# Reordering the first stages of a graph and mixture-of-experts kernel, and letting its experts gather and scatter their own rows

**Profile.** The page is one execution under the profiler, slowest core; times in us unless marked ns, Lnnn a source line. Parts: engine busy times, 40 slices in busy tenths (PEclk is TensorE's granted clock), DMA queues, the critical chain, the costliest instruction groups (busy, mean ns, idle before and its releaser), DMA issues. The chain is left out here.

```text
span 5890.3 us, 78278 instructions
## 1 busy us (share of the span) xinstructions
PE 3832.4 (65%) x15820; PEld 3000.5 (51%) x15821; DVE 2080.5 (35%) x5322; ACT 1910.4 (32%) x4743; POOL 2996.7 (51%) x2623
## 2 busy tenths in 40 slices
PE   2666666666586089999435555666755566665798
PEld 1555555555475068888333444454534444544665
DVE  4444444555365211111242222223522222226433
ACT  1222222222243022222133333333533333336432
POOL 1888888888600600000327777777077777760000
PEclk9777788888795599999777788888877878886699
DMA  6666666666640255555223333333133333330000
GB/s 211 89 88 89 88 88 88 88 88 88 123 187 0 89 203 184 187 187 183 83 82 101 102 102 101 102 101 96 42 102 102 102 102 102 102 93 0 14 20 20
DMA packets 381616, 591.93 MB, mean 100 GB/s; under 512 B 62834, under 2 KB 304283, under 8 KB 379748
## 3 DMA queue, kind: packets, MB, share of 16 engines
q0 software_dynamic: 198960, 354.71, 29.3%
q1 hardware_dynamic: 176086, 230.08, 11.8%
q10 hardware_dynamic: 6510, 6.47, 0.3%
HBM read 405.49 MB, written 186.09 MB: 100 GB/s over the span
## 5 line engine op out<-in xcount | busy, mean ns | idle before, releaser
L631 POOL DMA_INDIRECT T<-h_rows,segment_sum_idx x1568 | 1538.4, 981 | 680.7 <-issue 395.4
L667 PE MATMUL bank<-T 128*128 128x256 f32 x3904 | 1237.0, 480 | 807.1 <-PEq L66 806.7
L667 PEld LDWEIGHTS bank<-T 128*128 128x128 f32 x3904 | 914.8, 243 | 1128.9 <-issue 968.2
L419 POOL DMA_INDIRECT node_sums<-T,scattered_sum_idx x784 | 1216.8, 1552 | 309.8 <-issue 219.0
L647 ACT ACTIVATE T<-T,segment_sum_edge 128x256 f32<-128x256 f32 x1568 | 668.0, 496 | 1169.7 <-DMA T<-h_rows,segment_sum_idx 1169.7
L484 PE MATMUL bank<-X,T 128*128 x1952 | 624.4, 477 | 88.2 <-PEq L66 85.5
L478 PE MATMUL bank<-T 128*128 128x128 f32 x1952 | 352.1, 337 | 448.8 <-PEq L66 448.8
L694 DVE TENSOR_TENSOR A<-A,bank 128x256 f32 x488 | 204.9, 420 | 1101.6 <-DVEq L66 1101.3
L484 PEld LDWEIGHTS bank<-X,T 128*128 128x128 f32 x1952 | 458.5, 247 | 184.0 <-issue 108.8
L478 PEld LDWEIGHTS bank<-T 128*128 128x128 f32 x1952 | 310.7, 239 | 462.4 <-issue 457.5
L1687 POOL DMA_INDIRECT T<-ys_rows,combine_ring x100 | 99.0, 990 | 846.5 <-ACT combine_ring L1698 816.3
(11 more groups left out here) (266 smaller groups left out, 4526.8 us busy)
## 6 DMA issues: line engine op xcount, KB each, us to landing
T<-in_L_ffn_W SPq DMA_DIRECT2D x52, 1024.0 KB
A<-in_L_ffn_W SPq DMA_DIRECT2D x52, 1024.0 KB, 7.4
T<-src_lanes SPq DMA_DIRECT2D x196, 128.0 KB, 3.2
T<-h_rows,segment_sum_idx POOLq DMA_INDIRECT x1568, 2.7
node_sums<-A POOLq DMA_DIRECT2D x3, 6528.0 KB, 33.9
A<-node_sums SPq DMA_DIRECT2D x36, 512.0 KB, 5.3
xs_rows<-A SPq DMA_DIRECT2D x1, 14848.0 KB, 38.6
T<-xs_rows SPq DMA_DIRECT2D x52, 256.0 KB, 2.7
```

Of the source, the lines that this page charges most:

```text
L419: pool.indirect_dma_start(c.sum_dram[at % COPIES], bass.IndirectOffsetOnAxis(ap=idx[:, h % LR, j:j + 1], axis=0), msg[:, h % LR * G + j, : ...
L631: pool.indirect_dma_start(msg[:, h * G + j, :], None, c.h_dram, bass.IndirectOffsetOnAxis(ap=idx[:, h, j:j + 1], axis=0)).then_inc(landed[ ...
L667: mm = pe.matmul(acc[s][:, 0:D], hot[:, s, j, :], msg[:, h * G + j, :], start=(j == 0), stop=(j == G - 1))
```

**Starting point.**

- median of 3 runs: 5890.41 us (5883.26 to 5895.05)
- the profiled execution's own time: 5892.06 us
- its span, first to last instruction: 5890.3 us
- TensorE clock granted, mean: 0.819 of full speed
- busy: PE / POOL / DVE / ACT: 65% / 51% / 35% / 32% of the span

**Reference program.**

```
ln = _layernorm
# block 1: graph sum, two dense layers with batch norm
a = ln(x)
h = (1 + eps) * a + segment_sum(edge_weight * a[src], dst)
h = bn_relu(bn_relu(h @ W1 + b1) @ W2 + b2);   x = x + h
# block 2: 8 experts, the best two of each token
t = ln(x);  p1, p2, e1, e2 = top2(softmax(t @ Wr + br))
y_e = gelu((ln(t) * g_e + b_e) @ W1_e + b1_e) @ W2_e + b2_e
x = x + (p1 * y_e1 + p2 * y_e2) / (p1 + p2)
# block 3: twice  relu(. @ w1 + b1), segment_sum over edges, @ w2, batch norms
# block 4: shared MLP and 4 small experts;  x = x + result
```

**Change tried.** First stages: SP asks for the first parts of all three edge lists at once and then for the rest; x comes after them, in pieces (32 tiles on ACT's queue, which wait until SP has asked for all edges, 16 on POOL's). The statistics of x, the parameters, their records and the zeros of the node sums move from `prepare` into `scattered_sum`: parameters and zeros stand first on SP's queue there, the statistics follow `ahead_of` of the first group on DVE, and the records come after SP's last list of src.

Experts: `norm_product` no longer fills anything. `router` no longer scatters rows: ACT norms the 50 tiles into A, SP writes them to `xn_rows` in token order, and DVE and PE make, by 100 products of a matrix of lanes with a matrix of columns, a list with the token row of each slot. In `expert_ffn` POOL gathers a tile's rows from `xn_rows` by that list and scatters the results to `y2_rows`, which holds two rows per token, one for each rank. `combine_message` then takes the place of `combine` and the first `message_rows`: it loads both ranks in five contiguous parts, adds them into X, takes the statistics of a part, and norms, turns and multiplies its blocks; the bias comes in through a product with a row of ones.

The first group's matrices (L498 to L509) now come before the statistics, which stood in `prepare` behind the lists. The diff, cut to its core:

```diff
 prepare, SP
             for i in order:
+                sp.dma_start(raw[i][0:GR, 0:GE], a[names[i]][0:GR * GE].rearrange("(r e) -> r e", e=GE)).then_inc(edges_in[i], 16)
+            for n, i in enumerate(order):
                 e = a[names[i]]
-                sp.dma_start(raw[i][0:GR, 0:GE], e[0:GR * GE].rearrange("(r e) -> r e", e=GE)).then_inc(edges_in[i], 16)
+                sp.wait_ge(pads, n + 1)
                 sp.dma_start(raw[i][0:full - GR, GE:2 * GE],
...
+            sp.sem_inc(edges_asked, 1)
...
 prepare, ACT and POOL
+            act.wait_ge(edges_asked, 1)
+            for lo in range(0, X_POOL, 8):
+                load_x(act, lo, lo + 8, lo // 16)
...
+            for lo in range(X_POOL, FULL, 4):
+                load_x(pool, lo, lo + 4, 2)
+            pool.memset(c.zeros, 0.0).then_inc(blank, 1)
...
-            for k in range(COPIES):
-                pool.dma_start(c.sum_dram[k].rearrange("(p n r) d -> p n (r d)", p=P, r=ZERO // D),
...
 scattered_sum, SP
+            for k in range(COPIES):
+                sp.dma_start(c.sum_dram[k].rearrange("(p n r) d -> p n (r d)", p=P, r=ZERO // D),
+                             c.zeros[:, None, :].to_broadcast([P, SUM_ROWS * D // P // ZERO, ZERO])).then_inc(c.blanked[k], 16)
             for h in range(LR, UN):
                 lane(0, h)
...
 scattered_sum, ACT and PE
+            act.wait_ge(mean_ready[0], 1)
+            centre(act, early)
+            act.wait_ge(mean_ready[1], 1)
+            centre(act, late_act)
+            root(act, go, done, c.rstd)
...
+            in_order(pe, ahead_of, now, lambda: pe.wait_ge(centred, NB))
...
 router, ACT, PE and DVE
+                for t in range(NB):
+                    ins = act.activation(c.A[:, t, :], c.X[:, t, :], ACT.Identity,
+                                         bias=shift2[:, t:t + 1], scale=scale2[:, t:t + 1])
...
+                for q in range(n2 // HB):
+                    r = q % HR
+                    take(pe, hot_ready[r])
+                    for u in range(HB):
+                        n = q * HB + u
+                        mm = pe.matmul(c.ps[6][:, 0:COLS], hot_slot[r][:, u, :], hot_tile[r][:, u, :],
+                                       start=(n == 0), stop=(n == n2 - 1))
...
+            for q in range(n2 // HB):
...
+                tt(hot_slot[r], c.iota[:][:, None, :].to_broadcast([P, HB, P]), bcast(both(lane)[:, at], P), ALU.is_equal)
+                for u in range(HB):
+                    n = q * HB + u
+                    ins = ts(hot_tile[r][:, u, :], tiles[:], both(column)[:, n:n + 1], both(value)[:, n:n + 1], ALU.is_equal, ALU.mult)
...
-            with dve.Fori(1, NB // SLOTS) as q:
-                for s in range(SLOTS):
-                    dve.wait_ge(scattered[s], q * 32)
-                    send(q * SLOTS + s, s)
...
 expert_ffn, POOL
+            for s in range(SLOTS):
+                gather(s)
+            last = last_step(pool)
+            with pool.Fori(0, last) as q:
+                for s in range(SLOTS):
+                    scatter(s)
+                    gather(s)
+                    pool.wait_ge(y_out[s], q * 32 + 32)
+                    pool.sem_inc(y_free[s], 1)
...
 combine_message (new), DVE, PE
+    PARTS = ((0, 6), (6, 16), (16, 26), (26, 38), (38, 50))
...
+            for n, (lo, hi) in enumerate(PARTS):
+                r = n % 2
+                take(dve, y_in[r], 32)
+                for k in range(2):
+                    for t in range(lo, hi):
+                        ins = dve.scalar_tensor_tensor(c.X[:, t, :], y[r][:, k, (t - lo) * D:(t - lo + 1) * D], c.pick[:, t, k:k + 1],
+                                                       c.X[:, t, :], ALU.mult, ALU.add)
+                    chain(dve, ins, v)
...
+                for t in range(lo, hi):
+                    stat_tile(dve, c, t)
...
+                finish_stats(dve, go, done, c, v, slice(lo, hi))
...
+                for q in range(2):
+                    at = out[s][:, q * D:(q + 1) * D]
+                    pe.matmul(at, one[:], bias[:], start=True, stop=False)
+                    for k in range(KD):
+                        mm = pe.matmul(at, col[s][:, k, q * P:(q + 1) * P], w[:, k, :], start=False, stop=(k == KD - 1))
...
 combine_message (new), ACT: the order of a block's three steps
+            for j in range(NJ):
+                if j + 2 < NJ:
+                    normed(j + 2)
+                if j + 1 < NJ:
+                    turn_copy(j + 1)
+                relu(j)
```

More of the change, by code:

```diff
@@ L368, in run, with centre @@
         added = [sem(f"added{n}") for n in range(NS)]
+        par_in, par_turned, cols, record_out = sem("par_in"), sem("par_turned"), sem("cols"), sem("record_out")
+        scaled = sem("scaled")
+        go, done, mean_ready, centred = sem("go"), sem("done"), pair(sem, "mean_ready"), sem("centred")
+        early, late = range(0, FULL // 2), range(FULL // 2, NB)
+        late_act = late[-10:]
+        def centre(act, tiles):
+            for t in tiles:
+                act.activation(c.X[:, t, :], c.X[:, t, :], ACT.Identity, bias=minus_mean[:, t:t + 1]).then_inc(centred, 1)
         def tiles_of(eng, g):
@@ L550, in _, with means, statistics @@
                 dve.sem_inc(same_free[r], 1)
-            in_order(dve, ahead_of, now)
+            def means(tiles, n):
+                at = slice(tiles[0], tiles[-1] + 1)
+                for t in tiles:
+                    stat_tile(dve, c, t)
+                dve.drain().then_inc(v, 1)
+                take(dve, v)
+                chain(dve, tt(minus_mean[:, at], c.st[:, at, 1], c.st[:, at, 4], ALU.add), v)
+                chain(dve, ts(minus_mean[:, at], minus_mean[:, at], -0.5, None, ALU.mult), v)
+                dve.sem_inc(mean_ready[n], 1)
+            def statistics():
+                for part, n in ((0, 2), (1, X_POOL // 8 - 2), (2, (FULL - X_POOL) // 4), (3, 1)):
+                    dve.wait_ge(c.x_in[part], 16 * n)
+                    if part == 1:
+                        means(early, 0)
+                means(late, 1)
+                for t in late:
+                    if t not in late_act:
+                        ts(c.X[:, t, :], c.X[:, t, :], minus_mean[:, t:t + 1], None, ALU.add).then_inc(centred, 1)
+                finish_stats(dve, go, done, c, v)
+                dve.sem_inc(scaled, 1)
+                dve.wait_ge(c.eps_in, 16)
+                chain(dve, ts(c.eps[:], c.eps[:], 1.0, None, ALU.add), v)
+                dve.wait_ge(par_turned, 2)
+                dve.tensor_copy(c.pcol[:], c.ps[7][:, 0:2 * P]).then_inc(cols, 1)
+            in_order(dve, ahead_of, now, statistics)
     stage(nc, run, "scattered_sum")
@@ L1021, in run @@
         normed, prod, out_free = sem("normed"), pair(sem, "prod"), pair(sem, "out_free")
-        blank, filled = sem("blank"), sem("filled")
-        share = 29
-        zeros = flat(c.A)[:, 0:share * D]
-        @block.gpsimd
-        def _(pool):
-            pool.memset(zeros, 0.0).then_inc(blank, 1)
         @block.sync
@@ L1521, in _ @@
-            for s in range(SLOTS):
-                send(s, s)
-            with dve.Fori(1, NB // SLOTS) as q:
-                for s in range(SLOTS):
-                    dve.wait_ge(scattered[s], q * 32)
-                    send(q * SLOTS + s, s)
+            for r in range(HR):
+                take(dve, listed[r])
+            chain(dve, dve.scalar_tensor_tensor(full[:], c.ps[6][:, 0:COLS], 0.25, slots[:], ALU.add, ALU.add), v)
+            dve.tensor_copy(c.out_idx[:], full[:]).then_inc(v, 1)
@@ new lines, in _, with turn_rows, product @@
+            normed(0)
+            normed(1)
+            turn_copy(0)
+            for j in range(NJ):
+                if j + 2 < NJ:
[3 more added lines that the diff above has]
+                relu(j)
+        @block.tensor
+        def _(pe):
+            def turn_rows(j):
+                s = j % 2
+                take(pe, row_ready[s])
+                turn_to_cols(pe, c, row[s], turn[s]).then_inc(turned[s], 1)
+            def product(j):
+                s = j % 2
+                take(pe, col_ready[s])
+                if j >= 2:
+                    take(pe, out_free[s])
+                for q in range(2):
[3 more added lines that the diff above has]
+                        mm = pe.matmul(at, col[s][:, k, q * P:(q + 1) * P], w[:, k, :], start=False, stop=(k == KD - 1))
+                mm.then_inc(prod[s], 1)
+            pe.wait_ge(w_in, 16)
+            pe.wait_ge(b_in, 16)
+            pe.wait_ge(one_made, 1)
+            turn_rows(0)
+            for j in range(NJ):
+                if j + 1 < NJ:
+                    turn_rows(j + 1)
+                product(j)
@@ L1717 @@
+    stage(nc, run, "combine_message")
 SH2, EN, EH1, EH2 = 128, 4, 128, 64
@@ L1923, in build @@
         expert_ffn(nc, c, a)
-        combine(nc, c)
-        message_rows(nc, c, a["L1_gnn_c1_w1"], a["L1_gnn_c1_b1"], from_x=True)
```

(1 more changed line is left out.)

428 lines of the change are left out of this document (228 added, 200 removed).

**After the run.** The kernel now needs 3.4% less time.

The changed kernel takes 5689.1 us (median of 4 runs, 5675.84 to 5692.53) against 5886.84 us of the kernel before (4 runs). The ratio is 0.9657, with a 95% interval of 0.9642 to 0.9672. The forecast was 5677 us, within 5640 to 5722. The profiled execution took 5692.53 us, with a span of 5690.8, so the sum of the prediction stands against 5892.06 - 5692.53 = 199.5 us.

What follows compares the result with a forecast made beforehand. It took the start as waiting for data, the scatter stage and router's end as POOL-bound, the expert loop as PE-bound; -21 + 0 - 92 + 0 + 5 - 107.5 = -215.5 from 5892.06 gave 5677 us, range 5640 to 5722.

Steps and rivals of the forecast that it cites:

- The start: From the begin to the third scatter: -21 us, at 106.5 in place of 127.77, with bounds of -28 and -12.
- each list's 97 rows go through one engine at 25 GB/s: Edge list loads: a second part of 97 rows uses one DMA engine of 16, 7.9 us each, 24 for three.
- x can only be put behind: Start: reordering requests can't speed the one engine, only put x's 16 us share behind; third list at 36, not 44.61.
- Router to experts: From the end of the router's slots to the first expert product: -92 us, from 162.7, with bounds of -82 and -98.
- The expert loop: Expert tiles: 0 us, PE still needing 15.05 us per tile and POOL's cycle staying under it; bounds -5 and +15.
- its end: Behind the last expert tile: +5 us, two scatters (2.5) and POOL's stage end (9.6) before the next stage.
- nearer to 8 if the barrier takes half: Expert loop: POOL's cycle per tile is under 14.6 us, and nearer to 8 if the barrier takes half of 9.57.
- second rival: Expert loop: POOL holds it with a 16.5 us cycle, +75 us, 5752 us; a third of that likelier, 5702; chance 0.07.
- `combine_message`: The stage replacing `combine` and `message_rows`: 122 us against 229.5, -107.5 us, with bounds of -97 and -118.
- 25 blocks (86 us) nearly keep pace with DVE: `combine_message`: PE takes 3.45 us a block, nearly keeping pace with DVE, whose last statistics come at 93.5 us.
- The rival of the low clock: `combine_message`: PE stays at clock 0.50, 6.9 us a block, stage 200 us, total 5755 us; chance 0.08.
- 134 us after their last addition at clock 0.9 or more: Sign in the profile after: the stage behind the experts ends 134 us after their last addition, clock 0.9 or more.

Runs made afterwards that it cites:

- run 1: Changed kernel with each edge list's second part asked for as 96 rows and 1 row, not 97: third scatter at 91.57 us in place of 109.90.
- run 2: Changed kernel without ACT's wait until all edges are asked for, so x loads beside the lists: third list and third scatter each 10.4 us later.
- run 3: Changed kernel with SP asking for the three zero fills ahead of the 23 parameters: third scatter at 120.24 us in place of 109.9.
- run 4: Changed kernel with the zero fills asked for by ACT behind x in the first stage, not by SP: third scatter at 103.32 us in place of 109.9.
- Run 9: Changed kernel with five unused fills on POOL in each expert tile, about 4.5 us: expert loop 780.0 us beside 779.6.
- run 6: Changed kernel without the bias products in `combine_message` (output lacks that bias): stage 108.5 us in place of 134.4.
- run 7: Changed kernel with the bias as three bf16 rows in place of one fp32 row: 5677.65 us, ratio 0.9624 to the kernel before; `combine_message` 117.2 us.
- experiment 8: Changed kernel with unused identity turns on PE in `combine_message`, three runs, the last also reordering ACT's copy: stage 131.4, 135.8 and 131.5 us, against 134.4.

**Why the prediction held, point by point.**

**The start (-21, measured -17.9).** The step "each list's 97 rows go through one engine at 25 GB/s" is shown by run 1, "x can only be put behind" by run 2, which asked for x beside the lists and had them later, and that the zeros decide by runs 3 and 4. (The numbers are those of the experiments.) The term was 3 us too large: the third list came at 38.50 and not at 36, and the zeros were through 0.9 us later behind the list than worked out (71.4 in place of 70.5). One step inside it was off: the signal that all edges are asked came at 25.8 and not at 20, for the first list was there only at 18.78. POOL's 16 tiles of x, asked for from 2.45 on, were loaded beside it, which the prediction left out; that they made it late was not tested.

**Router to experts (-92, measured -97.4).** Right in mechanism; rounds of 1.97 for 2.1 give 2.6 us of the difference, and the first product came 14.7 us behind the list's finish in place of the 17.2 of the sum. PE, which I feared at the lower clock, made a round's ten passes in 1.34 us, at a granted clock of 0.90 in the mean of the rounds, and waited for DVE. No run varies this term; it is read from the rows.

**The expert loop (0, measured -3.0) and its end (+5, measured +7.5).** Run 9 shows that POOL has room. The prediction's figure for POOL's cycle, "nearer to 8 if the barrier takes half", does not come out of its own numbers (5.0 and half of 9.57 are 9.8), and the 9.1 of its second rival stands in no row; the measured 4.8 and 3.05 make 7.9. From the last scatter's end (2748.38) to the next stage are 11.5 us, where I took the 9.6 of `combine`.

**`combine_message` (-107.5, measured -95.1)** is the term that was mis-sized, by 12.4 us. The step that failed is "25 blocks (86 us) nearly keep pace with DVE". A block costs 3.81 us at full clock and not 3.45, and 7.2 at the clock of 0.50 that the first five had, so PE was the bound from the second part on. DVE alone would have been earlier than forecast, at 85.8 (run 6); through ACT's order DVE was then held up too (10.92, 1.50 and 5.46 us ahead of the last three reciprocals), and the statistics ended at 102 and not at 93.5. Runs 6 and 7 show the cause from the other side: with some 1.5 and 0.83 us less of PE per block the stage takes 108.5 and 117.2, most of it by the bias. The rival of the low clock named the right engine but had it at 0.50 throughout; the clock rose at 2811, 51.6 us into the stage. How the 12.4 divide can only be estimated, since no run held the clock up: from the first block of the second part, 35.6 us in, to the rise are 16 us, and at the price of 0.47 us for each us at the lower clock (last section) they cost about 8; the dearer block and what it holds up would be the rest, less what DVE saved. The sign "134 us after their last addition at clock 0.9 or more" did not come: it was 149.2 us, and the clock of the stage was 0.80 in the mean.

**The rest (0, measured +6.6).** The two `segment_sum` stages and what follows were not changed; POOL's gathers there took 986 ns in the mean after and 981 before, 1568 of them, which is some 7.6 us. In the runs of the experiments the same stretch took 2785.7 to 2793.8 us, and the four runs of the changed kernel are 16.7 us apart, so this is no effect of the change that these runs could show.

**How good the number was.** Against the forecast the terms are off by +3.1, -0.3, -5.4, -3.0, +2.5, +12.4 and +6.6, together +16.0. That the terms that came out better hide 8.7 us of those that came out worse is luck; without them the time would be at some 5701 us in the profiled execution, still inside the range.

**What to carry to other kernels.**

Before transfers are reordered, look at how many DMA engines carry each: three lists of 97 rows each, at 25 GB/s, gave 18 us when they were cut into 96 and 1, as much as the whole reordering of the first stages before it. When a small product is added to a matrix engine that is nearly full, price it in its passes and in the waits between them, and look at whose list the next engine's wait stands in: here the bias of one row cost some 1.5 us of each 3.81. And a large fill is not placed by its own wait alone: the small transfers that were asked for behind it here came late, at 103.5 us on its own queue and at 84.6 on another, in place of 59.2.

**What was not expected of the hardware.**

PE's clock in `combine_message` differs from run to run with the same code for that stage. It rose to 1.00 some 32 us behind the first block in the changed kernel's profile (stage 134.4 us) and in run 1 (134.7), 39 us behind it in runs 3 and 4 (137.8 and 137.9), and only after 61 and 67 us in runs 2 and 9 (147.9 and 151.1). In both of these it had been up for a moment and then fell, behind a pause of PE of 3.29 and 3.24 us; it then stayed at 0.50 for 44 and 51 us, though PE was busy throughout (44.00 of 44 us from 2816 on in run 2, 50.00 of 50 from 2807 on in run 9). In the last run of experiment 8 it fell twice with no such pause. From these six runs the price of the clock can be read: each us that the clock rises later makes the stage 0.47 to 0.48 us longer (16.7 us for 35.7 us between the changed kernel and run 9, 3.4 for 7.2 between it and run 3). What decides when it rises stays open.
